# Rounding the query and key weights of each head on ScalarE instead of GpSimd

**Profiler page.** The page is one execution under the profiler, slowest core; times in us unless marked ns, Lnnn a source line. Parts: engine busy times, 40 slices in busy tenths (PEclk is TensorE's granted clock), DMA queues, the critical chain, the costliest instruction groups (busy, mean ns, idle before and its releaser), DMA issues.

```text
span 620.2 us, 10103 instructions
## 1 busy us (share of the span) xinstructions
PE 558.5 (90%) x3272; PEld 490.6 (79%) x3272; DVE 432.9 (70%) x789; ACT 318.8 (51%) x954; POOL 328.6 (53%) x420
## 2 busy tenths in 40 slices
PE   3999999999969799999987799999996889998294
PEld 2788889998858688898877689898886778887194
DVE  5476564665788876666789985666689986645974
ACT  3567665565555456456544465655644356554100
POOL 4433675534475487453466685653456864802841
PEclk9999999999998999999998999999997989999677
DMA  8485321012102010032102100140111100100000
GB/s 261 148 231 186 103 69 34 1 53 69 43 26 60 26 35 20 17 119 61 38 19 67 34 17 18 33 118 21 33 35 34 32 20 18 53 34 1 0 1 34
DMA packets 50501, 34.47 MB, mean 56 GB/s; under 512 B 2816, under 2 KB 50336, under 8 KB 50336
## 3 DMA queue, kind: packets, MB, share of 16 engines
q1 hardware_dynamic: 50464, 34.00, 18.3%
HBM read 31.87 MB, written 4.22 MB: 58 GB/s over the span
## 4 chain that ended last, share of the span: by engine, by line
PE 59%; DVE 28%; ACT 7%; issue 4%; POOL 1%; DMA 0%; DVEq 0%; ACTq 0%
PE bank_s L856 7%; DVE kv_mem L231 5%; PE bank_o L809 4%; DVE kv_mem L235 4%; PE bank_o L811 4%; PE bank_o L810 4%; DVE vals_lo L613 3%; PE bank_v L809 3%; PE bank_v L810 3%; PE bank_q L809 3%; PE bank_v L811 3%; PE bank_q L811 3%; PE bank_q L810 3%; PE bank_k L811 3%; PE bank_k L809 3%
## 5 line engine op out<-in xcount | busy, mean ns | idle before, releaser
L457 ACT ACTIVATE probs<-bank_s,neg_max 128x128 f32<-128x128 f32 x256 | 90.6, 367 | 131.8 <-DVE neg_max L585 131.8
L339 POOL TENSOR_TENSOR w_hi<-w_raw,zero 128x512 fp32r<-128x512 f32 x64 | 73.5, 1148 | 97.2 <-PE bank_k L811 97.2
L809 PE MATMUL bank_o<-wo_hi,vals_hi 128*128 128x256 f32 x256 | 76.8, 300 | 25.1 <-DVE vals_lo L613 25.1
L342 POOL TENSOR_TENSOR w_lo<-w_raw,w_hi 128x512 fp32r<-128x512 f32 x64 | 94.9, 1483 | 5.0
L601 DVE TENSOR_TENSOR probs_lo<-probs,probs_hi 128x512 fp32r<-128x512 f32 x64 | 60.3, 942 | 40.8 <-ACT probs_hi L465 40.4
L364 POOL TENSOR_TENSOR kv_mem<-ctx_T 128x256 f32<-128x256 f32 (+7 forms) x128 | 61.1, 512 | 52.2 <-PE bank_x L930 28.0
L585 DVE TENSOR_REDUCE neg_max<-bank_s 128x4 f32<-128x512 f32 x64 | 44.0, 688 | 55.3 <-PE bank_s L856 55.1
L613 DVE TENSOR_TENSOR vals_lo<-v_sb,vals_hi 128x512 fp32r<-128x512 f32 x64 | 48.9, 764 | 40.7 <-ACT vals_hi L475 40.7
L809 PEld LDWEIGHTS bank_o<-wo_hi,vals_hi 128*128 128x128 f32 x256 | 50.2, 196 | 31.3 <-DVE vals_lo L613 30.1
L811 PE MATMUL bank_o<-wo_hi,vals_lo 128*128 128x256 f32 x256 | 74.0, 289 | 0.0
L810 PE MATMUL bank_o<-wo_lo,vals_hi 128*128 128x256 f32 x256 | 73.8, 288 | 0.0
(11 more groups left out here) (110 smaller groups left out, 1444.8 us busy)
## 6 DMA issues: line engine op xcount, KB each, us to landing
w_raw<-in_L_attn_w_qkv SPq DMA_DIRECT2D x128, 128.0 KB, 2.3
inputs<-in_x SPq DMA_DIRECT2D x8, 256.0 KB, 3.4
gated<-in_L_attn_w_qkv SPq DMA_DIRECT2D x8, 256.0 KB, 3.6
gated<-in_L_attn_w_o SPq DMA_DIRECT2D x8, 256.0 KB, 4.2
inputs<-in_ctx SPq DMA_DIRECT2D x4, 512.0 KB, 3.6
x<-in_x SPq DMA_DIRECT2D x4, 512.0 KB, 4.5
toeplitz_rows<-padded_kernel SPq DMA_DIRECT2D x1, 2048.0 KB, 12.7
toeplitz<-toeplitz_rows SPq DMA_DIRECT2D x1, 2048.0 KB, 8.0
```

The source lines that it names most:

```text
L339: nc.gpsimd.tensor_tensor(hi, raw, zero[:, :].to_broadcast([P, 2 * KC * HD]), ALU.add).then_inc(w_hi_ready, 1)
L342: nc.gpsimd.tensor_tensor(lo, raw, hi.bitcast(F32), ALU.subtract).then_inc(w_ready, 1)
L457: last = nc.scalar.activation(probs[:, b], bank_s[:, b * SEQ:(b + 1) * SEQ], ACT.Exp, bias=neg_max[:, h % 2, b:b + 1], accum_out=row_sum[: ...
L809: nc.tensor.matmul(out_, a_hi, b_hi, start=start, stop=False)
```

**Old kernel.**

- time, median of 3 runs: 621.0 us (620.88 to 622.24)
- span of the profiled execution: 620.2 us
- TensorE matmuls busy: 558.5 us, 90%
- VectorE busy: 432.9 us, 70%
- GpSimd busy: 328.6 us, 53%
- ScalarE busy: 318.8 us, 51%

**Task.**

```python
q, k, v = split(layernorm(x) @ w_qkv)                # 16 heads of 128
x = x + (softmax(q @ k.T / sqrt(128)) @ v) @ w_o
kv = einsum('bhil,bhjl->bijhl', ctx, ctx)            # 32 channels, i and j of 8
y = causal_conv(kv, ssm_kernel) + kv * D
x = x + einsum('bijhl,bhil->bjhl', y, layernorm(x))
x = x + layernorm(x) @ binarize(weight).T + bias
```

**Patch.** ScalarE copies the raw weights of head t+1 to the rounded tile in step t, right after it has saved the queries of head t; the first two heads are done before its first other work, and the first two heads of the next group in the last step. It waits for the load and for the last keys that used the tile. GpSimd waits for that copy and makes the residual alone; it no longer waits for the load itself.

```diff
--- before.py
+++ after.py
@@ -332,12 +332,9 @@
 
                 r = h % 2
                 after(pool, qk_done[1], g * HEADS + h - 1)
-                pool.wait_ge(w_loaded[r], g * 16 * HEADS + 32 * (h // 2 + 1))
                 raw = w_raw[:, r].rearrange("p m c n -> p (m c n)")
                 hi = w_hi[:, r].rearrange("p m c n -> p (m c n)")
                 lo = w_lo[:, r].rearrange("p m c n -> p (m c n)")
-                nc.gpsimd.tensor_tensor(hi, raw, zero[:, :].to_broadcast([P, 2 * KC * HD]),
-                                        ALU.add).then_inc(w_hi_ready, 1)
                 pool.wait_ge(w_hi_ready, g * HEADS + h + 1)
                 nc.gpsimd.tensor_tensor(lo, raw, hi.bitcast(F32), ALU.subtract).then_inc(w_ready, 1)
 
@@ -441,6 +438,14 @@
                     act.wait_ge(xT_done, 2 * g + c + 1)
                     after(act, v_done, g * HEADS)
                     nc.scalar.activation(xT_hi[:, c], bank_qk[c][:, :], ACT.Copy).then_inc(xT_hi_ready, 1)
+
+            def weights_high(g, h):
+
+                r = h % 2
+                after(act, qk_done[1], g * HEADS + h - 1)
+                act.wait_ge(w_loaded[r], g * 16 * HEADS + 32 * (h // 2 + 1))
+                nc.scalar.activation(w_hi[:, r].rearrange("p m c n -> p (m c n)"),
+                                     w_raw[:, r].rearrange("p m c n -> p (m c n)"), ACT.Copy).then_inc(w_hi_ready, 1)
 
             def save_qk(g, h, m):
 
@@ -517,6 +522,10 @@
                 for t in range(HEADS):
                     if kind != "after":
                         save_qk(g, t, 0)
+                        if 0 < t < HEADS - 1:
+                            weights_high(g, t + 1)
+                        if t == HEADS - 1 and not last:
+                            weights_high(g + 1, 0)
                     read_bank(kind, g, (t, 0))
                     if runs(kind, t - 2):
                         probs_high(g, t - 2)
@@ -527,6 +536,7 @@
                     if runs(kind, t - 1):
                         exps(g, t - 1)
                     if t == HEADS - 1 and not last:
+                        weights_high(g + 1, 1)
                         xT_high(g + 1)
                     if runs(kind, t - 2):
                         vals_high(g, t - 2)
@@ -536,6 +546,8 @@
                         prep_high(t // 2 + 2)
                     read_bank(kind, g, (t, 3))
 
+            weights_high(0, 0)
+            weights_high(0, 1)
             xT_high(0)
             prep_high(0)
             prep_high(1)
```

**Effect.** Run time went up by 0.78%.

The changed kernel takes 626.6 us, median of 15 runs (622.3 to 629.74), against 621.71 us (619.32 to 624.28) for the kernel before in the same rounds: a ratio of 1.0078, 95% interval 1.0058 to 1.0097. It is slower by 0.8%, where 616 us had been forecast. The profiled execution is among its quickest: 622.99 us, with a span of 621.0 us; what the other executions spend beyond it, no trace shows. One execution of a kernel further down, the one with the first group on GpSimd, took 909.5 us at a granted clock of 0.574 and is left out of its time.

The account below looks back on a forecast made before the run. TensorE was taken to carry 59% of the chain and VectorE 28%, VectorE setting the pace in steps with mixing products. 621.0 - 3 - 2 - 2 + 2 = 616 us, 609 to 623 in 8 of 10 cases.

Parts of the forecast that it names:

- neither GpSimd nor ScalarE ends the run: Whole run: GpSimd loses 64 roundings, 73.5 us, ScalarE gains about 41 us of copies; neither sets the end, GpSimd's effect on VectorE matters.
- GpSimd's lighter load would speed up VectorE's residual of the probabilities: VectorE's 64 residuals: 16 us excess over GpSimd-quiet time, 0.4 of it counting, GpSimd's weight work cut 44%: about 3 us gained.
- other VectorE work would gain 2 us: VectorE's normalisation, value residual and layer norms, with smaller excesses beside GpSimd, may bring 2 us more.
- the mixing products 2 us in three groups: GpSimd, waiting for ScalarE's copy, does its products later, apart from VectorE's: some 0.7 us in each of three groups.
- 2 us are lost where the copy stands before ScalarE's reads of the shared bank: In some steps ScalarE's copy precedes its reads of the shared bank, for which TensorE waits: 2 us charged.
- the copy fits into ScalarE's idle time before the rounding of the probabilities: ScalarE otherwise idles before rounding the probabilities, so the copy, 634 ns each, fits there.
- The net gain of 5 us: Whole kernel: 621.0 us less gains of 3, 2 and 2 us, plus 2 us lost, to 616 us.
- The strongest way to the other side: VectorE-bound steps: GpSimd's products come late, its weight residual meets the normalisation, about 626 us; slower overall was given 0.21.

**Why the prediction was wrong.**

The main cause of the loss is a load in the first of the four groups, the only one that also loads and splits the value and output weights. ScalarE's copy comes after the queries of the step before are saved, later than GpSimd's rounding did, so GpSimd's residual of these weights comes later too; SyncE waits for that residual before it loads further query and key weights, and the loads of value and output weights stand behind that wait in its program. They left 2.5 and 6.35 us later for the first two pairs, ScalarE stood still 5.2 us in all for such loads, and the first group lost 10.5 us. With these loads moved one head earlier in SyncE's program and nothing else in the changed kernel altered, it took 615.52 us, 1.1% below the kernel before.

- *That neither GpSimd nor ScalarE ends the run, since GpSimd is 1% of the chain.* This is the step that failed. The share told how little GpSimd's own work had held anyone up. It did not tell what GpSimd's signal releases, and the sum had no term for that: it went from GpSimd to VectorE and to the shared bank, and never to the loads. With only the first group's weights rounded on ScalarE the kernel took 632.53 us, 10.2 us over the kernel before; with the rounding of all groups there and those loads one head earlier, 615.52 us.
- *That GpSimd's lighter load would speed up VectorE's residual of the probabilities, 3 us on the path.* This failed too, in its sign. The mean rose from 942 to 1075 ns. The copy stands just ahead of the rounding of the probabilities in ScalarE's order, so in 49 of the 64 steps VectorE's residual now starts while GpSimd's runs. In one step GpSimd's ran from 51.49 to 52.76 us and VectorE's from 51.90 to 53.30 us, 1.40 us for an instruction that takes 0.69 alone (the two lines are at the end of this item). The Trainium skill, page "SBUF — State Buffer", section "SBUF: two separate sides", says that VectorE with two inputs in SBUF and GpSimd share a pair of ports which one instruction holds to its end while the other waits. The trace agrees: VectorE's ended 0.54 us after GpSimd's, and 0.53 to 0.56 us after it in all 49 steps. But this was not the loss: with the copy moved behind the rounding the residual fell to 709 ns and the kernel took 631.06 us.

```profile
51.49 1.27 POOL L339 TENSOR_TENSOR w_lo<-w_raw,w_hi 128x512 fp32r<-128x512 f32 x1 [9.11 <-ACT w_hi L447]
```

```profile
51.90 1.40 DVE L613 TENSOR_TENSOR probs_lo<-probs,probs_hi 128x512 fp32r<-128x512 f32 x1 [3.73 <-ACT probs_hi L470]
```

- *That other VectorE work would gain 2 us, and the mixing products 2 us in three groups.* Right in direction, and larger. The value residual fell from 764 to 695 ns and the normalisation from 781 to 740 ns. The run of seven products that took 3.40 us beside GpSimd's takes 1.56 us in the third group, since GpSimd's own run now comes after it; the eight products of a later step went from 4.01 to 2.42 us. The trace has the gain here: over the whole run TensorE waited 25.1 us for the value residual, which follows such work in VectorE's order, and waits 14.7 us now. Two runs in the timeline of the kernel before, GpSimd's seven products and VectorE's eight:

```profile
324.53 3.59 POOL L235 TENSOR_TENSOR gated<-conv,ln_T 128x224 f32<-128x224 f32 x7
```

```profile
341.91 4.01 DVE L231 TENSOR_TENSOR kv_mem<-conv,ln_T 128x256 f32<-128x256 f32 x8
```

The timeline of the changed kernel, VectorE's seven and eight products and then GpSimd's seven:

```profile
331.92 1.56 DVE L235 TENSOR_TENSOR kv_mem<-conv,ln_T 128x224 f32<-128x224 f32 x7
...
348.62 2.42 DVE L231 TENSOR_TENSOR kv_mem<-conv,ln_T 128x256 f32<-128x256 f32 x8
```

```profile
336.28 3.58 POOL L235 TENSOR_TENSOR gated<-conv,ln_T 128x224 f32<-128x224 f32 x7
```

What TensorE waited for the value residual, before and after (us in total, times, longest us):

```profile
PE bank_o L809 <- DVE vals_lo L613: 25.1, 12, 4.7
```

```profile
PE bank_o L821 <- DVE vals_lo L625: 14.7, 9, 2.6
```

- *That 2 us are lost where the copy stands before ScalarE's reads of the shared bank.* Right in direction. TensorE's waits for the reads of the context in that bank rose from 0.6 to 1.7 us over the whole run, and its other waits for ScalarE's reads there stayed as they were. With the loads out of the way the first group still lost 2.4 us between its first and last head, most of it not in these reads: there TensorE's waits for them rose by 0.5 us, and those for the residual of the probabilities by 1.1 us.
- *That the copy fits into ScalarE's idle time before the rounding of the probabilities.* In part: ScalarE's idle time there fell from 50.9 to 13.9 us, but VectorE's wait for that rounding rose from 40.4 to 60.7 us.
- *The net gain of 5 us.* With the first group back on GpSimd the kernel took 615.82 us, and with the loads moved 615.52 us, against 622.32 us before. The gain was there in the groups without those loads. That it came near 5 us is in part luck, since the 3 us for the residual of the probabilities went the other way and the products brought more.
- *The strongest way to the other side: that GpSimd would deliver its products late and collide with the normalisation, 626 us.* The time fits and the reason does not. VectorE waited 1.7 us in all for late products, over the whole run, and the normalisation became faster.

**What to carry to other kernels.**

When an operation moves to another engine or to a later place, follow its semaphore to every waiter, the queue that issues loads among them, and then to whatever stands behind that waiter in program order. A small share of the chain means that nobody waits now; it says nothing of how much later the signal may come. Check the first pass of a loop by itself: work that is done only there can have less slack than the same code in later passes.

**What the runs showed of the hardware.**

An idle stretch of TensorE of 3.04 us was followed by matmuls 0.43 us apart instead of 0.23, for about 5 us; the granted clock was 0.78 over 54 to 66 us, against 1.00 in the same stretch with the loads moved. So a wait on a load cost more than its own length. In the kernel before, a wait of 4.70 us in each of the last three groups was followed by a clock of 0.50. In the changed kernel 2.53 to 2.61 us were left of it, and the clock behind it was 0.53 in the second group (192.5 to 196 us) and 1.00 in the fourth (474 to 478 us).

VectorE's sums over the free dimension took about 1.21 us in the changed kernel as before (means of 1208 and 1209 ns), also beside GpSimd: one ran from 336.79 us on, within GpSimd's seven products. VectorE's products with two inputs in SBUF slowed beside GpSimd about twofold, the seven from 1.56 to 3.40 us and the residual of the probabilities from 0.69 to 1.40 us.
